# LSTM part of a graph network in four chunks of eight graphs staggered by one unit, with earlier row statistics and the sums on VectorE

### What is the reference?

```python
h = jnp.maximum(_layernorm(x), 0.0)
# L0: normalised adjacency, two linear layers, each with a batchnorm over all nodes
agg = jnp.einsum('nm,bmd->bnd', A_hat, h)
out = _batchnorm(jax.nn.relu(_batchnorm(agg.reshape(-1, d) @ W1.T + b1, g1, be1)) @ W2.T + b2, g2, be2)
x = x + out.reshape(b, n, -1)
# L1: two graph layers, then LSTMs over windows of 1, 2, 3 and 4 nodes
h = jnp.maximum(_layernorm(x), 0.0)
h = jax.nn.relu(jnp.einsum('ts,bsh->bth', adj, h @ Wg0 + bg0))
h = jax.nn.relu(jnp.einsum('ts,bsh->bth', adj, h @ Wg1 + bg1))
for p in range(1, 5):
    nw = 256 // p
    wins = h[:, :nw * p, :].reshape(B * nw, p, H)
    last = _lstm_last(Wih[p - 1], Whh[p - 1], bih[p - 1], bhh[p - 1], wins)  # p steps, gates i, f, g, o
    h = h.at[:, jnp.arange(nw) * p + (p - 1), :].set(last)
return x + h
```

### What does the change do?

- Each of four chunks holds eight graphs, and all four are in flight for the whole LSTM part. Chunk c is c units behind chunk 0. A window of 1 takes four units of 64 windows, of 2 two parts of 64, of 3 two parts of 43 and 42, of 4 one part of 64. A unit has at most 512 columns.
- The gates' buffers form a ring of four units.
- Node 2p and node 2p+1 lie on partition p: x is loaded with a pair of nodes side by side, and even and odd nodes form the two tiles that before held nodes 0 to 127 and 128 to 255. Nodes with an even number get their last value before windows of 4, so their sum, transposes, addition and store are put in while the windows of 4 run; for odd nodes half the sum is taken there too, and the last product is written straight into the summed tile.
- All sums of head and tail are made on VectorE.
- At the start VectorE waits for the load of x that it needs and not for a count that SyncE keeps after all its issues; the statistics of the first four graphs come ahead of the scaling of the adjacency, with most of their small arithmetic on VectorE.

```diff
-        x_row = at("x_row", [P, TT, B, D], F32, AT_X)
+        x_row = at("x_row", [P, B, TT, D], F32, AT_X)
         z1 = at("z1", [P, HH, NG, GC], F32, AT_Z)
-        h_hi = at("h_hi", [P, NG, GC], F32R, AT_Z)
-        h_lo = at("h_lo", [P, NG, GC], F32R, AT_Z + 32 * KIB)
+        h_hi = at("h_hi", [P, CHUNKS, CB * N], F32R, AT_Z)
+        h_lo = at("h_lo", [P, CHUNKS, CB * N], F32R, AT_Z + 32 * KIB)
...
-        h_sum = at("h_sum", [P, 2, GC], F32, AT_Z2 + 24 * KIB)
+        mid_hi = at("mid_hi", [P, CHUNKS, BANK], F32R, AT_Z2)
+        mid_lo = at("mid_lo", [P, CHUNKS, BANK], F32R, AT_Z2 + 8 * KIB)
+        cell = at("cell", [P, CHUNKS, BANK], F32, AT_Z2 + 16 * KIB)
+        sum_even = at("sum_even", [P, CB, P], F32, AT_Z2 + 24 * KIB)
+        sum_odd = [at(f"sum_odd{k}", [P, CB, P], F32, offset)
+                   for k, offset in enumerate((AT_Z2 + 28 * KIB, AT_R + 8 * KIB, AT_R + 12 * KIB))]
...
+            windows = N // w
+            parts = -(-windows * CB // BANK)
+            for part in range(parts):
+                first, end = (-(-windows * k // parts) for k in (part, part + 1))
+                for s in range(w):
+                    STEPS.append((w, s, first, end - first))
         LAST = len(STEPS) - 1
-        BEHIND = (0, 0, 0, 0)
-        TURN = (0, 1, 2, 3)
-        ROWS_AFTER, ROWS_APART = 5, 2
-        ORDER, due, units = [], [], 0
-        rounds = (NG // HALF) * len(STEPS)
-        for r in range(rounds + max(BEHIND)):
-            for q in TURN:
-                if 0 <= r - BEHIND[q] < rounds:
-                    turn, n = divmod(r - BEHIND[q], len(STEPS))
-                    ORDER.append((turn * HALF + q, n))
+        LAST_WHOLE = LAST - SKIP
+        BEHIND = (0, 1, 2, 3)
+        SUM_AFTER, ROWS_AFTER = 2, 4
+        ORDER, sums, pieces, units = [], [], [], 0
+        for r in range(len(STEPS) + max(BEHIND)):
+            for c in range(CHUNKS):
+                n = r - BEHIND[c]
+                if 0 <= n <= LAST:
+                    if sums and sums[0][0] <= units:
+                        ORDER.append(("sum", sums.pop(0)[1], 0))
+                    if pieces and pieces[0][0] <= units:
+                        ORDER.append(("rows", *pieces.pop(0)[1]))
+                    if n == LAST:
+                        ORDER.append(("sum", c, 1))
+                    ORDER.append(("unit", c, n))
                     units += 1
-                    if due and due[0][1] <= units:
-                        ORDER.append((due.pop(0)[0], None))
-                        due = [(g, max(at_unit, units + ROWS_APART)) for g, at_unit in due]
+                    if n == LAST_WHOLE:
+                        sums.append((units + SUM_AFTER, c))
+                        pieces += [(units + ROWS_AFTER + half, (c, 0, half)) for half in range(2)]
                     if n == LAST:
-                        due.append((turn * HALF + q, units + ROWS_AFTER))
-                        due.sort()
-        AT_END = [g for g, _ in due]
-        ORDER += [(g, None) for g in AT_END]
-        assert [g for g, n in ORDER if n is None] == list(range(NG))
-        UNIT = {}
-        for g, n in ORDER:
-            if n is not None:
-                UNIT[g, n] = len(UNIT)
-        def row_banks(g):
-            if g in AT_END:
-                first = 2 * (AT_END.index(g) % 4)
-                return first, first + 1
-            return 1, 5
-        LAST_G = NG - 1
-        SUMS = 2
+                        pieces += [(units + 1 + half, (c, 1, half)) for half in range(2)]
+                    pieces.sort()
+        ORDER += [("rows", *piece) for _, piece in pieces]
...
+                PIECE[tuple(which)] = len(PIECE)
+                done = len(UNIT) == units
+                ROW_BANK[tuple(which)] = 1 + 4 * ((len(PIECE) if done else len(UNIT)) % 2)
...
+        def chain_done(c, n):
+            return UNIT[c, n - 1] + 1 if STEPS[n][0] > 1 else 0
+        def cell_of(c, n):
+            w, s, first, count = STEPS[n]
+            if w == 1:
+                return gate[:, UNIT[c, n] % SLOTS, 0, 0:count * CB]
+            return cell[:, c, 0:count * CB]
...
-                for t in range(TT):
-                    sp.dma_start(x_row[:, t, first:first + graphs, :],
-                                 x[first:first + graphs, t * P:(t + 1) * P, :].rearrange("b p d -> p b d")
-                                 ).then_inc(ld_x[n], 16)
-            sp.dma_start(raw_a[:, :, :], adj.rearrange("(t p) m -> p t m", p=P)).then_inc(ld_adj, 16)
+                sp.dma_start(x_row[:, first:first + graphs, :, :],
+                             x[first:first + graphs, :, :].rearrange("b (p t) d -> p b t d", t=TT)).then_inc(ld_x[n], 16)
...
-            for n in range(len(LOADS)):
-                sp.wait_ge(ld_x[n], 16 * TT)
-                sp.sem_inc(x_landed, 1)
...
+            for c, t, half in PIECE:
+                rows = slice(c * CB + half * GB, c * CB + (half + 1) * GB)
+                sp.wait_ge(row_ready, PIECE[c, t, half] + 1)
+                sp.dma_start(out[rows, :, :].rearrange("b (p t) d -> p t b d", t=TT)[:, t, :, :],
+                             x_row[:, rows, t, :]).then_inc(out_done, 16)
...
+                if n == 0:
+                    half_r, v4, less_mean2 = (lnt1[:, c, t, rows] for t in (2, 4, 5))
+                    pool.wait_ge(st_ready, 1)
+                    link(pool.tensor_tensor(half_r, v4, powers[:, 0:RG], ALU.pow))
+                    pool.tensor_tensor(shift1[:, c, rows], less_mean2, half_r, ALU.mult)
+                    pool.tensor_scalar(rstd1[:, c, rows], half_r, 2.0, None, ALU.mult).then_inc(stat_ready, 1)
+                    pool.wait_ge(stat_ready, 1)
...
-            for g in range(LAST_G):
-                pool.wait_ge(h_done, UNIT[g, LAST] + 1)
-                if g >= SUMS:
-                    pool.wait_ge(out_ps, g - SUMS + 1)
-                pool.tensor_tensor(h_sum[:, g % SUMS, :], h_hi[:, g, :].bitcast(F32), h_lo[:, g, :].bitcast(F32),
-                                   ALU.add).then_inc(sum_ready, 1)
...
+            def unit(c, n):
                 w, s, first, count = STEPS[n]
-                cols, q = count * GB, g % HALF
-                x_hi, x_lo = (seq(t, g, w, s, first, count) for t in (h_hi, h_lo))
-                if s == 0 and w > 1:
-                    pe.wait_ge(h_done, slot_done(g, n))
-                for f in gates_of(n):
-                    bank_free(4 * k + f)
-                    last = three(ps[:, 4 * k + f, 0:cols], wl_hi[:, w - 1, f, :], wl_lo[:, w - 1, f, :],
+                u = UNIT[c, n]
+                cols, bank = count * CB, 4 * (u % 2)
+                x_hi, x_lo = (seq(t, c, w, s, first, count) for t in (h_hi, h_lo))
+                if w == 1:
...
+            def rows_out(c, t, half):
+                if t == 0:
+                    pe.wait_ge(even_ready, c + 1)
                 else:
-                    pe.wait_ge(sum_ready, g + 1)
-                v = h_sum[:, g % SUMS, :].rearrange("p (t b) -> p b t", b=GB)
-                for t in range(TT):
-                    for b in range(GB):
-                        last = pe.transpose(ps[:, row_banks(g)[t], b * D:(b + 1) * D], v[:, b, t * P:(t + 1) * P], ident[:, :])
+                    pe.wait_ge(odd_ready, c + 1)
+                    pe.wait_ge(h_done, UNIT[c, LAST] + 1)
+                bank = ROW_BANK[c, t, half]
+                bank_free(bank)
+                for b in range(GB):
+                    last = pe.transpose(ps[:, bank, b * D:(b + 1) * D],
+                                        (sum_even, sum_odd[c % 3])[t][:, half * GB + b, :], ident[:, :])
                 last.then_inc(out_ps, 1)
+                held[bank] = (held.get(bank, (0, 0))[0], PIECE[c, t, half] + 1)
...
+                if u >= SLOTS:
+                    act.wait_ge(h_done, u - SLOTS + 1)
...
+            def load_stats(n, c, first, graphs):
+                dve.wait_ge(ld_x[n - 1], 16)
+                for b in range(first, first + graphs):
+                    for t in range(TT):
+                        m = (b // GB * TT + t) * GB + b % GB
+                        last = dve.bn_stats(lnst1[:, c, m, :], x_row[:, c * CB + b, t, :])
+                return last
+            def first_rows(c, rows):
+                stats = lnst1[:, c, rows, :]
+                mean2, diff, both_, sq, v4, less_mean2 = (lnt1[:, c, t, rows] for t in range(6))
+                even, odd = stats[:, :, 1], stats[:, :, 4]
+                dve.tensor_tensor(mean2, even, odd, ALU.add)
+                dve.tensor_tensor(diff, even, odd, ALU.subtract)
+                link(dve.tensor_tensor(both_, stats[:, :, 2], stats[:, :, 5], ALU.add))
+                dve.tensor_tensor(sq, diff, diff, ALU.mult)
+                dve.tensor_scalar(less_mean2, mean2, -1.0, None, ALU.mult)
+                link(dve.tensor_scalar(v4, both_, 4.0 / D, 4.0 * EPS, ALU.mult, ALU.add))
+                dve.tensor_tensor(v4, v4, sq, ALU.add).then_inc(st_ready, 1)
```

(160 more changed lines are left out.)

103 lines of the change are left out of this document (45 added, 58 removed).

### What did one profiled run look like?

The page is one execution under the profiler, slowest core; times in us unless marked ns, Lnnn a source line. Parts: engine busy times, 40 slices in busy tenths (PEclk is TensorE's granted clock), DMA queues, the critical chain, the costliest instruction groups (busy, mean ns, idle before and its releaser), DMA issues.

```text
span 509.0 us, 7760 instructions
## 1 busy us (share of the span) xinstructions
PE 441.1 (87%) x2725; PEld 389.3 (76%) x2725; DVE 381.1 (75%) x771; ACT 307.9 (60%) x545; POOL 115.5 (23%) x238
## 2 busy tenths in 40 slices
PE   2088997994499999999999999999789999999962
PEld 1077884443499998997688999999667889999962
DVE  3669888888375866546986877867999678687685
ACT  1257766924638354639966866766768577586640
POOL 1799800002644537200000000002410000000050
PEclk9999999998699999999999999999999999999996
DMA  9820000000000000000000000000112000000005
GB/s 247 214 68 1 0 0 1 1 0 0 0 1 1 1 0 2 1 0 1 1 1 0 1 1 1 2 1 0 38 52 78 0 1 0 1 3 1 0 1 165
DMA packets 21597, 11.31 MB, mean 22 GB/s; under 512 B 655, under 2 KB 21566, under 8 KB 21566
## 3 DMA queue, kind: packets, MB, share of 16 engines
q1 hardware_dynamic: 21484, 10.88, 7.8%
q10 hardware_dynamic: 82, 0.02, 0.0%
HBM read 6.71 MB, written 4.19 MB: 21 GB/s over the span
## 4 chain that ended last, share of the span: by engine, by line
PE 49%; DVE 30%; ACT 9%; POOL 6%; issue 3%; SPq 2%; DVEq 0%; ACTq 0%; POOLq 0%
PE ps L392 13%; PE ps L394 12%; PE ps L393 12%; ACT gate L758 6%; PE ps L472 5%; DVE gate L1006 5%; DVE h_lo L1074 3%; DVE gate L1059 3%; DVE cell L1057 3%; DVE h_hi L1068 3%; SPq L275 2%; DVE gate L1065 2%; DVE cell L1071 2%; POOL lnt L347 2%; DVE x_row L1032 2%
## 5 line engine op out<-in xcount | busy, mean ns | idle before, releaser
L758 ACT ACTIVATE gate<-ps,lbias 128x256 f32<-128x256 f32 (+2 forms) x312 | 159.8, 583 | 65.5 <-PE ps L394 39.2
L392 PE MATMUL ps<-h_hi,wl_hi 128*128 128x256 f32 (+2 forms) x312 | 104.8, 336 | 4.6 <-DVE h_lo L1074 3.9
L393 PE MATMUL ps<-h_lo,wl_hi 128*128 128x256 f32 (+2 forms) x312 | 102.8, 329 | 0.0
L394 PE MATMUL ps<-h_hi,wl_lo 128*128 128x256 f32 (+2 forms) x312 | 102.7, 329 | 0.0
L384 POOL TENSOR_TENSOR h_sum<-h_hi,h_lo 128x1024 f32<-128x1024 f32 x7 | 18.9, 2696 | 271.2 <-DVE h_lo L1074 264.4
L392 PEld LDWEIGHTS ps<-h_hi,wl_hi 128*128 128x128 f32 x312 | 59.2, 190 | 13.2 <-DVE h_lo L1074 8.4
L394 PEld LDWEIGHTS ps<-h_hi,wl_lo 128*128 128x128 f32 x312 | 59.1, 189 | 4.5
L393 PEld LDWEIGHTS ps<-h_lo,wl_hi 128*128 128x128 f32 x312 | 59.2, 190 | 4.0
L1059 DVE TENSOR_TENSOR gate<-gate 128x256 f32<-128x256 f32 (+2 forms) x48 | 26.8, 558 | 46.6 <-ACT gate L758 46.6
L392 PE MATMUL ps<-mid_hi,wl_hi 128*128 128x256 f32 (+2 forms) x192 | 59.8, 311 | 0.0
L393 PE MATMUL ps<-mid_lo,wl_hi 128*128 128x256 f32 (+2 forms) x192 | 59.7, 311 | 0.0
(11 more groups left out here) (147 smaller groups left out, 964.0 us busy)
## 6 DMA issues: line engine op xcount, KB each, us to landing
out_dram<-x_row SPq DMA_DIRECT2D x16, 256.0 KB, 2.6
x_row<-in_x_dram SPq DMA_DIRECT2D x6, 512.0 KB, 7.2
x_row<-in_x_dram SPq DMA_DIRECT2D x4, 256.0 KB, 4.2
raw_l<-in_L_gnn_Wih_dram SPq DMA_DIRECT2D x4, 256.0 KB, 3.8
raw_l<-in_L_gnn_Whh_dram SPq DMA_DIRECT2D x3, 256.0 KB, 5.1
raw_a<-in_adj_dram SPq DMA_DIRECT2D x1, 256.0 KB, 2.8
raw<-in_L_gnn_W_dram SPq DMA_DIRECT2D x2, 128.0 KB, 3.4
raw_g<-in_L_gnn_Wg_dram SPq DMA_DIRECT2D x2, 64.0 KB, 2.0
```

What stands on the lines that cost most here:

```text
L392: pe.matmul(dst, w_hi, m_hi, start=start, stop=False, skip_group_check=True)
L393: pe.matmul(dst, w_hi, m_lo, start=False, stop=False, skip_group_check=True)
L394: return pe.matmul(dst, w_lo, m_hi, start=False, stop=stop, skip_group_check=True)
L758: act.activation(gate[:, q, f, 0:cols], ps[:, 4 * (u % 2) + f, 0:cols], ACT.Tanh if f == 2 else ACT.Sigmoid, bias=lbias[:, col:col + 1]).t ...
```

### How long did it take before?

| | |
|---|---|
| median of 3 runs | 510.41 us |
| profiled execution, its own time / span | 510.83 / 509.0 us |
| PE busy | 441.1 us (87%), 2725 matmuls |
| DVE busy | 381.1 us (75%) |
| ACT busy | 307.9 us (60%) |
| POOL busy | 115.5 us (23%) |
| mean granted clock | 0.972 |

### Did it help?

Run time went down by 3.4%.

The kernel after takes 493.98 us (median of 4 runs, 492.45 to 494.08), the kernel before 510.60 us on the same chip: a ratio of 0.966, 95% interval 0.963 to 0.969, or 16.6 us less. The profiled executions have spans of 492.3 and 509.0 us.

What follows compares the result with a forecast made beforehand. TensorE was taken to set the pace in the LSTM part, with the gain to come from stretches where it starves: 510.4 - 1 (matmuls) - 11 (lost time) - 5 (end) - 5 (start) = 488.4 us; predicted 488, between 480 and 499.

Steps and rivals of the forecast that it cites:

- The start: Before the first aggregation (24.3 us): statistics, held back by SyncE's count until 13.8 us, can begin near 8; 5 us gained.
- The end: After the last gates: only odd nodes of the last chunk left, 7 us instead of 16, less 4; 5 us gained.
- Larger matmuls: LSTM part, windows of 4: half as many matmuls of 512 columns, 74.5 us become 73.5; 1 us gained.
- The lost time of TensorE: LSTM part: 20 us lost at short units and the change of halves; staggered chunks, no second half bring back 10 to 12.
- The sums on VectorE: LSTM part: eight sums of about 1.2 us each eat little, as VectorE has room in the long stretches.
- The stagger: LSTM part: staggered chunks, with no second half, were to bring back 10 to 12 us of TensorE's lost time.

### Why the time fell to 494 us and not to 488

**The main cause.** The time fell by 16.6 us, through two things outside the gate matmuls, while the stretch of gate matmuls stayed at 260 us. First, an earlier start: with the start alone put into the kernel before, the time was 502.83 us against 510.84, 8.0 us less, and the LSTM part began at 221.6 instead of 229.5 us; in the full change it began at 223.1. Second, a short end: from the last gate matmul to the end of the span it is 9.2 us instead of 19.4. With the even rows' work put behind the last unit the kernel took 502.67 us, and this end was 26.7 us. That is the time of the kernel before with the new start alone (502.83 us): the rest of the change, chunks of eight graphs, the stagger, larger matmuls and sums on VectorE, brings nothing in all as long as the even rows wait until the end (the stretch is then 9.2 us shorter than the old one and the end 7.3 us longer).

**The start (forecast 5 us, measured 6.4 in the full change, 8.0 alone): right, a little small.** Statistics began at 7.0 instead of 13.8 us. Before, VectorE sat idle for 5.2 us of this ahead of them, until the count that SyncE kept behind all its issues; the rest is the new order. The first aggregation began at 16.6 instead of 24.3 us; it follows the statistics by 9.5 instead of 10.5 us, mostly through the small arithmetic on VectorE. This is a chain of dependent work, so that nearly all 7.7 us were kept. Seven profiled executions with the new start had LSTM parts that began between 221.6 and 224.8 us, all with the first aggregation at about 16.6 us; so 3 us of scatter arise between, where the granted clock's mean from 16.5 to 110 us also varied, from 0.96 to 1.00.

**The end (forecast 5 us, measured 10.2): right in its mechanism, too small by half.** I had taken the old end as 16 us, the new one as 7, and 4 us more for the last chunk's steps, which have nothing beside them. The old end is 19.4 us and the new one 9.2, and those steps cost less: 1.8 us are lost in the last unit, within the stretch.

**Larger matmuls (forecast 1 us, measured 2.3 us).** I read 0.115 us for 256 columns and 0.150 us for 340 from counts in windows of 10 and 20 us, which include matmuls already running when the window opens. By the distances of starts within a unit it is 0.1195 and 0.153 us. Over 648 matmuls four nanoseconds are 3 us: twice the columns save 3.9 us in windows of 4. But windows of 3 with eight graphs a chunk run at 0.155 to 0.158 us, which costs 1.6 us, so that the matmuls' own time falls from 239.8 to 237.5 us.

**The lost time of TensorE (forecast 10 to 12 us back, measured 2 us more lost): wrong, and the step that failed.** It was right that the change between two halves was the largest hole: 12.3 us beyond the matmuls' own time, and with one pass over four chunks it is gone. It was wrong that nothing would take its place. By the trace 9.4 of these 12.3 us were gaps of TensorE at four pieces of row work (eight transposes each, back to rows, for the addition to x on VectorE) of the first four groups, that stood there, with waits of up to 2.98 us for VectorE's additions to x; the change moved row work, it did not remove it (no run took these pieces alone out of the kernel before). Moving the even rows' sums, transposes and additions among the units costs 9.2 us of the stretch: moved behind the last unit they let it shrink from 260.0 to 250.8 us. I had called this work small, as VectorE has room. Its share of busy time says nothing here: VectorE takes its instructions in the order of the program, and each piece couples TensorE to its place in that order. A piece, now four transposes, takes a gate's bank until the addition frees it (3.8 us of waits in seven places, one of them behind a piece of odd rows). Apart from these 9.2 us, a piece of odd rows behind the unit that follows a chunk's last one waits 1.15 us for the last product, three times. With the pieces of odd rows one unit later the kernel took 491.22 us and the stretch 257.1.

**The sums on VectorE (forecast: they eat little, 1.2 us each): too small a size, and the effect only in part shown.** I took 1.2 us from a sum whose output was contiguous. The even sums write one float32 in every 512 bytes and take 2.02 us, and one of them, between a piece's transposes and its addition, is part of a wait of 1.0 us. The Trainium skill, "SBUF — State Buffer", "Door 1: The DMA port swizzle", says that SBUF works in lines of 16 bytes and that each access that crosses to a new line pays; 2.02 against 1.22 us for as many elements agrees in direction, though inputs and output changed together; so does the product of 512 elements, with contiguous inputs both times, 1.04 us where its output is scattered and 0.69 where it is not. With the sums on GpSimd the kernel took 496.86 us, 2.9 us more, so that VectorE is the better place. How much their time costs TensorE no run shows, since with the sums on GpSimd VectorE's busy time fell by 4.3 us and not by their 12.5: where they ran side by side, a product of VectorE took 2.08 instead of 1.04 us, and the transposes behind it waited 1.9 us longer. The kernel before pays this too: one of its products took 2.88 instead of 0.68 us beside a sum on GpSimd. The Trainium skill, "GPSIMD Engine Reference", "3.1 Elementwise — side-by-side cycle accounting", has a float32 addition of two tensors of 2048 elements 1.96 times slower on GpSimd. The traces agree for the old, contiguous sum of 1024 elements: 2.45 us in the median of seven against 1.22 us, 2.0 times. The scattered one took 2.38 us on GpSimd while VectorE was idle, and 2.02 on VectorE, only 1.2 times.

**The stagger (part of the expected gain): not borne out.** With all four chunks in step the kernel took 492.07 us, a ratio to before of 0.964 (0.961 to 0.968) against 0.966 (0.963 to 0.969): the same. In step TensorE loses 4 us more before the row pieces (7.9 against 3.6) and 9 us less from there on (9.5 against 18.9), and the end is 3.1 us longer. With even rows at the end the stagger was 2.6 us faster (502.67 against 505.23 us). The change between two halves is gone in step as well, so it is the single pass over four chunks of eight that ended it, not the stagger.

By terms: start -6.4, matmuls' own time -2.3, lost time +2.2, end -10.2: -16.7 us of span. The forecast was -5, -1, -11, -5. The end, the matmuls and the start came out too small by 5, 1.3 and 1.4 us and hid more than half of the 13 us of the failed term: that the sum came within 6 us is partly luck. What wasn't tried is freeing the gate's bank sooner, by an earlier place of the additions in VectorE's order.

### What carries over to other kernels?

When work is moved from the end into a saturated stretch, price it by the waits that it ties to the bottleneck's order (the bank that it holds, the product that it needs, its turn on an in-order engine), not by its length or by the other engine's busy share: here it gave 17.5 us at the end and took back 9.2. Place such a piece at least one unit behind what it needs; one unit was worth 2.9 us. Before moving work to GpSimd to relieve VectorE, look at how long VectorE's instructions take beside it: here 12.5 us of sums went over, and VectorE's busy time fell by 4.3. And look for the loss by stage, as length less count times the distance of starts; a count over a window was off by 3 us, and the span's busy shares hid all of the loss.

### What did the runs show that was not expected?

- The matmuls for windows of 3 with 344 columns and eight graphs ran at 3.76 to 3.81 us per 24 where those with 340 columns and four graphs took 3.66 to 3.70; at 336 columns they took 3.70 to 3.74 us. Columns alone explain 0.04 us of it (344 to 340), the rest is open.
- The profile's "issue" ahead of a transpose was a wait for another engine: it ended 0.10 us behind VectorE's last product, and it went when the piece was put one unit later.
- VectorE's instructions take up to 2.2 us longer beside a sum on GpSimd: 2.88 instead of 0.68 us in the kernel before, and with the sums of the kernel after put on GpSimd 2.40 us for a cast of 336 columns that takes 0.33 elsewhere.
- The granted clock of the same stretch (16.5 to 110 us) was between 0.96 and 1.00 in executions with the same code there, and the start of the LSTM part moved by up to 3 us with no change of the program.
